# Last attention: Q and K projected once and turned as two half chunks; scores as two 32-partition matmuls

## The chip, the core and the metric

The kernel runs on one core of one Trainium2 chip. A core has five engines with their own instruction queues: TensorE (PE in the profile; its weight loads are PEld), VectorE (DVE), ScalarE (ACT), GpSimd (POOL) and SyncE (SP), which issues most transfers. Matmul results land in PSUM, eight banks of 128 partitions by 512 fp32 columns; everything else is in SBUF. Engines wait for each other by semaphores. The metric is the time of one execution on the device, in microseconds, lower is better.

## What is computed

Eight sequences of 512 tokens and 128 channels pass through eight stages; each adds its output to x after a layer norm. The seventh is a causal attention with 16 heads of 64 channels, in which the scores of all heads are mixed by a small network before the softmax:

```python
qkv = jnp.dot(x, w_qkv).reshape(Bx, Lx, 3, H, D)
q = _apply_rope(q, cos, sin)          # x * cos + _rotate_half(x) * sin
k = _apply_rope(k, cos, sin)          # _rotate_half: concat([-x2, x1])
scores = jnp.einsum('bhid,bhjd->bhij', q, k) * scale
hdn = jax.nn.gelu(jnp.dot(combined, w1) + b1, approximate=False)
scores = scores + kerple[None] + refined
weights = jax.nn.softmax(scores, axis=-1)   # after the causal mask
```

Here `combined` holds, for one query and one key, the scores of the 16 heads and 16 distance terms. All arithmetic of this stage is fp32. The turn (rope) takes the first half x1 and the second half x2 of a head's 64 channels: x1 cos - x2 sin, and x2 cos + x1 sin.

## The kernel before

The sequences run one after the other in a loop on each engine, each a chain of stages that share one big SBUF tile (`arena`), a second one (`mixed_scores`, FREG in the code) and the eight banks. Every engine works through its own list in the order of the code. At the head of a sequence SyncE loads the projection weights of the last attention (`proj`, L336) into the low columns of FREG; they have the whole of the earlier stages to arrive. `b_qs`, a tile of an earlier attention, lies behind them, at column E_PROJ.

The last attention, `mixed_attention` in the lists of the four compute engines, has these parts.

Projection (L1351 to L1363). The weights hold Q, Q with its channels already rotated within each head, K, K rotated, and V. Round n makes 128 channels of Q (even n) or K (odd n) for all 512 tokens, in two banks: the plain and the rotated ones (L1362, L1363). VectorE multiplies them by the cosine and by the signed sine table into `tmp` (L997, L998), GpSimd adds the two (L468) into QT or KT. Two rounds are in flight: TensorE waits for the products of round n - 2 (`e_rope`), VectorE for the sum of round n - 2 (`e_add`). After round 16 come two of the eight value projections (L1368), and the scores wait for the last sum.

Scores (L1376 to L1384), in four blocks of 128 queries; block ib has keys up to its own end, so 128, 256, 384 and 512 columns. Head h reads 64 partitions of QT and KT (the lower half for even h, the upper for odd) and writes one of four banks in turn (`score_bank`). TensorE waits before each pair of heads until ScalarE has copied the heads that held both banks (`e_evac`); each matmul releases ScalarE's copy (L644) by `e_sc`. In the first block the other six value projections follow.

Mixing. When a block's 16 heads are copied, SyncE moves the copies into rows of 8 queries by 16 heads (L363), 16 transfers a block. TensorE then runs the small network on them (L1401 and L1417, with VectorE L1008 and L1022, ScalarE L656, GpSimd L486), ScalarE the exponentials (L661), TensorE transposes the weights (L1433), and ScalarE and VectorE copy those out. The scores of block ib + 1 stand on TensorE between these transposes and the products with V (L1445) and the output matmuls (L1452) of block ib, so the transfer for the next block runs beside those.

The prologue, once, prepares tables on VectorE in a serial chain (`setup`: each operation waits for the one before).

## Time and profile before

| | us |
|---|---|
| median of 3 runs | 5115.35 (5112.52 to 5125.95) |
| profiled execution, span from first to last instruction | 5114.0 |
| TensorE busy in it | 3947.9 (77%) |
| VectorE busy | 2357.7 (46%) |
| ScalarE busy | 1703.0 (33%) |
| GpSimd busy | 979.2 (19%) |

The profile gives no time for the profiled execution beside its span; the median of the runs is 1.35 us above it. How to read it: every fp32 matmul shows as two passes, each with its weight load, so 128 instructions stand as x256. Matmul ends are modelled, so the distance between starts is the safer number. The mean TensorE clock granted over the span is 0.805 of 2.4 GHz; the two levels are 1.2 and 2.4 GHz, shown as 0.50 and 1.00. In a timeline an entry with x4 is a run of four instructions merged, and [0.23 <-PE banks L1383] is the idle time of that engine ahead of it and what ended it.

### The profile page before, as it was taken

Reading aid. Unit: us, or ns where it says so; the run is one execution under the profiler, and the core shown is the slowest. Engines: PE = TensorE matmul, PEld = TensorE weight load, DVE = VectorE, ACT = ScalarE, POOL = GpSimd, SP = SyncE. Lnnn points to the kernel's source line nnn. Section 1 sums busy time; section 2 is a strip of 40 time slices with the busy share of each in tenths; the row PEclk is TensorE's granted clock in tenths of the full one; section 3 lists DMA queues with packets and bytes.
Section 4 is the critical chain, followed back from the end, with each engine's and each line's share of the span. In section 5 each row is a group of like instructions: output and inputs, shape, how many; then the busy total and the mean of one; then the engine's idle time right before and its main releaser. Section 6 shows DMA issues by size and latency. Waiting matters only on the chain.

```text
span 5114.0 us, 56000 instructions
## 1 busy us (share of the span) xinstructions
PE 3947.9 (77%) x19664; PEld 2230.5 (44%) x19664; DVE 2357.7 (46%) x6344; ACT 1703.0 (33%) x3857; POOL 979.2 (19%) x1385
## 2 busy tenths in 40 slices
PE   4688867788677886778866888678886788867888
PEld 2435444354443544435444354443443444434444
DVE  3463534635346443454434544346444454444543
ACT  1224412244122441224412344123441235313253
POOL 1031210311103111032110321104211041110411
PEclk8777977789778897788967889678896788967888
DMA  2101200011000210002100011000110001110011
GB/s 89 14 0 33 39 26 14 0 38 33 26 14 1 41 31 26 14 1 40 30 26 14 3 38 31 26 14 6 36 32 27 10 6 36 32 30 7 6 36 32
DMA packets 94033, 121.90 MB, mean 24 GB/s; under 512 B 22049, under 2 KB 86561, under 8 KB 92322
## 3 DMA queue, kind: packets, MB, share of 16 engines
q1 hardware_dynamic: 89890, 112.72, 10.2%
q0 software_dynamic: 3840, 5.27, 0.6%
q8 instruction: 174, 2.85, 0.2%
q14 instruction: 129, 1.06, 0.1%
HBM read 31.57 MB, written 2.10 MB: 7 GB/s over the span
## 4 chain that ended last, share of the span: by engine, by line
PE 49%; DVE 13%; issue 12%; SPq 8%; ACT 8%; DMA 6%; POOL 3%; POOLq 0%; DVEq 0%; ACTq 0%
SPq L363 7%; PE banks L1401 7%; PE banks L1417 3%; PE banks L1383 3%; PE banks L1445 3%; PE banks L1195 3%; PE banks L1362 2%; PE banks L1363 2%; DMA arena<-mixed_scores 2%; PE banks L1189 2%; DMA e_values<-arena 2%; DMA mixed_scores<-arena 2%; PE banks L1248 2%; PE banks L1236 1%; PE banks L1104 1%
## 5 line engine op out<-in xcount | busy, mean ns | idle before, releaser
L656 ACT ACTIVATE e_hidden<-e_hidden 128x448 f32<-128x448 f32 (+15 forms) x512 | 335.3, 656 | 743.2 <-DVE e_hidden L1008 742.5
L416 POOL TENSOR_TENSOR rstd<-var_plus_eps,constants 128x4 f32<-128x4 f32 x80 | 81.4, 1017 | 2102.0 <-DVE var_plus_eps L766 2102.0
L1008 DVE TENSOR_TENSOR e_hidden<-banks,e_hidden_table 128x448 f32<-128x448 f32 (+15 forms) x512 | 369.0, 721 | 179.1 <-PE banks L1401 177.3
L1401 PE MATMUL banks<-arena,weights_e 128*128 128x256 f32 (+7 forms) x1024 | 364.4, 484 | 57.7 <-DMA arena<-mixed_scores 56.4
L1417 PE MATMUL banks<-e_hidden,weights_e 128*64 128x32 f32 (+15 forms) x2048 | 368.7, 445 | 43.2 <-ACT e_hidden L656 41.3
L486 POOL TENSOR_TENSOR arena<-arena,weights_e 128x160 f32<-128x160 f32 (+7 forms) x256 | 199.3, 778 | 852.2 <-PE banks L1401 851.6
L1401 PE MATMUL banks<-mixed_scores,weights_e 128*128 128x128 f32 (+7 forms) x1024 | 307.0, 438 | 37.4 <-DMA mixed_scores<-arena 31.8
L1104 PE MATMUL banks<-weights_a,x_normed 128*128 128x128 f32 x256 | 78.8, 459 | 286.2 <-DVE x_normed L770 286.2
L1048 DVE TENSOR_TENSOR x<-banks,x 128x128 f32<-128x128 f32 x32 | 9.3, 292 | 595.5 <-PE banks L1452 595.5
L1219 PE MATMUL banks<-e_values,mixed_scores 128*128 128x512 bf16 (+3 forms) x512 | 159.3, 330 | 159.3 <-DMA e_values<-arena 151.7
L1401 PEld LDWEIGHTS banks<-arena,weights_e 128*128 128x128 f32 x1024 | 175.2, 195 | 233.5 <-issue 147.1
L905 DVE TENSOR_REDUCE row_max<-banks 128x1 f32<-128x512 f32 (+3 forms) x512 | 215.1, 483 | 130.6 <-PE banks L1221 128.0
L486 POOL TENSOR_TENSOR mixed_scores<-mixed_scores,weights_e 128x32 f32<-128x32 f32 (+7 forms) x256 | 141.1, 551 | 632.9 <-PE banks L1401 632.9
L529 ACT ACTIVATE x_normed_feature<-banks 128x256 f32<-128x256 f32 x144 | 53.0, 379 | 626.3 <-PE banks L1104 619.6
L590 ACT ACTIVATE arena<-banks 128x512 f32<-128x512 f32 (+3 forms) x512 | 213.1, 437 | 133.8 <-PE banks L1238 122.0
L1401 PEld LDWEIGHTS banks<-mixed_scores,weights_e 128*128 128x128 f32 x1024 | 192.8, 240 | 142.6 <-issue 53.7
L1022 DVE CUSTOM_DVE_ANT_0 arena<-banks,arena 128x160 f32<-128x160 f32 (+7 forms) x256 | 129.8, 507 | 224.6 <-PE banks L1417 224.6
L1383 PE MATMUL banks<-arena 64*128 64x384 f32 (+3 forms) x1024 | 209.0, 531 | 25.2 <-POOL arena L468 8.8
L1417 PEld LDWEIGHTS banks<-e_hidden,weights_e 128*64 128x64 f32 x2048 | 113.4, 151 | 255.5 <-issue 160.9
L1433 PE MATMUL banks<-weights_a,arena 128*128 128x128 f32 x768 | 159.1, 365 | 81.6 <-DVE arena L1037 50.8
L1022 DVE CUSTOM_DVE_ANT_0 mixed_scores<-banks,mixed_scores 128x32 f32<-128x32 f32 (+7 forms) x256 | 95.6, 373 | 232.1 <-PE banks L1417 210.0
L1445 PE MATMUL banks<-mixed_scores,e_values 128*64 128x128 f32 x1536 | 183.4, 402 | 6.5 <-ACT mixed_scores L666 6.5
(280 smaller groups left out, 7912.1 us busy)
## 6 DMA issues: line engine op xcount, KB each, us to landing
mixed_scores<-w_proj_dram SPq DMA_DIRECT2D x8, 2560.0 KB, 10.3
arena<-mixed_scores SPq DMA_DIRECT2D x32, 256.0 KB
arena<-mixed_scores SPq DMA_DIRECT2D x32, 240.0 KB
arena<-mixed_scores SPq DMA_DIRECT2D x32, 224.0 KB
arena<-mixed_scores SPq DMA_DIRECT2D x32, 208.0 KB
mixed_scores<-arena SPq DMA_DIRECT2D x32, 192.0 KB
mixed_scores<-arena SPq DMA_DIRECT2D x32, 176.0 KB
mixed_scores<-arena SPq DMA_DIRECT2D x80, 64.0 KB
```

Source lines behind the costliest of these rows:

```text
L363: sp.dma_start(mixed(ib, g, 0, n), raw_scores(ib)[QROWS * g:QROWS * (g + 1), :, 0:n]).then_inc(e_dma[g // 4], 16)
L486: nc.gpsimd.tensor_tensor(f, f, e_bias_table[:, table_at(ib, g):table_at(ib, g) + w], ALU.add).then_inc(e_fk, 1)
L590: A(b_pT[:, n % 8, 0:w], PS[:, 4 + n % 2, 0:w], ACT.Exp, scale=B_SCALE).then_inc(b_exp, 1)
L656: A(hid, hid, ACT.Gelu).then_inc(e_gelu, 1)
L905: V_.tensor_reduce(mx[:, h:h + 1], PS[:, n % 3, 0:P * (ib + 1)], AX.X, ALU.max).then_inc(b_max, 1)
L1008: V_.tensor_tensor(e_hidden[:, n % 2, :, 0:w], PS[:, k:k + 2, 0:w], e_hidden_table[:, :, at:at + w], ALU.add).then_inc(e_hadd, 1)
L1022: V_.tensor_tensor_reduce(out=f, in0=PS[:, 6 + n % 2, 0:w], in1=f, scale=1.0, scalar=-3e38, op0=ALU.add, op1=ALU.max, accum_out=mx[:, g:g ...
L1219: mm(PS[:, n % 3, 0:P * (ib + 1)], b_qs[:, blk, P * ib:P * (ib + 1)], b_ks[:, 8 * (h % 2) + blk, 0:P * (ib + 1)], start=True, stop=False)
L1383: mm(PS[:, score_bank(h), 0:w], QT[at:at + 64, h // 2, P * ib:P * (ib + 1)], KT[at:at + 64, h // 2, 0:w], start=True, stop=True).then_inc( ...
L1401: ins = mm(PS[:, 2 + 2 * (n % 2) + half, 0:width(ib, g)], W["e_mix_scores"][:, P * half:P * (half + 1)], mixed(ib, g, 0, width(ib, g)), st ...
L1417: ins = mm(PS[at:at + 64, 6 + n % 2, 0:width(ib, g)], W["e_mix_back"][:, P * half + at:P * half + at + 64], e_hidden[:, n % 2, half, 0:wid ...
L1445: ins = mm(o, V[:, jb, 2 * c + a, :], probs_T(ib)[:, jb, :, 2 * c + a], start=jb == 0, stop=jb == ib)
```

## The change

Q and K are projected once: the rotated copies are no longer loaded. The weights are laid out by groups of four heads so that a 128-channel chunk holds the first halves of four heads (32 partitions each) and the next chunk their second halves. A round, of which there are now eight, makes both chunks of a group; VectorE forms four products (first and second chunk, times cosine and times sine), and GpSimd subtracts two for the turned first halves and adds two for the turned second halves. The products go to `tmp` in even rounds and to `e_hidden`, free at that time, in odd ones. The sine table's sign is taken out once in the prologue. The load of the projection weights becomes 16 transfers with runs of 32 channels and one for V. A head's score is the sum of two matmuls over 32 partitions, into the same bank; four heads sit in four partition groups.

```diff
--- before.py
+++ after.py
...
-SETUP_KERPLE, SETUP_DVE = 19, 24
-E_PROJ = 5 * E_HEADS * E_HD
+SETUP_KERPLE, SETUP_DVE = 19, 26
+E_PROJ = 3 * E_HEADS * E_HD
...
+        def rope_products(n):
+
+            return tmp if n % 2 == 0 else e_hidden[:, :, :, :].rearrange("p a b t -> p (a b) t")
+
...
-                sp.dma_start(proj, w_proj[:, :]).then_inc(e_w, 16)
+                n_ch = E_HEADS * E_HD
+                for s in range(2):
+                    to = proj[:, n_ch * s:n_ch * (s + 1)].rearrange("p (u a h d) -> p u a h d", u=4, a=2, h=4)
+                    of = w_proj[:, 2 * n_ch * s:2 * n_ch * s + n_ch].rearrange("p (u h a d) -> p u h a d", u=4, h=4, a=2)
+                    for u in range(4):
+                        for half in range(2):
+                            sp.dma_start(to[:, u, half, :, :], of[:, u, :, half, :]).then_inc(e_w, 16)
+                sp.dma_start(proj[:, 2 * n_ch:], w_proj[:, 4 * n_ch:]).then_inc(e_w, 16)
...
-                    for n in range(16):
-                        pool.wait_ge(e_rope, n + 1)
+                    for n in range(8):
                         dst = QT if n % 2 == 0 else KT
-                        pair = tmp[:, 2 * (n % 2):2 * (n % 2) + 2, :]
-                        nc.gpsimd.tensor_tensor(dst[:, n // 2, :], pair[:, 0, :], pair[:, 1, :], ALU.add).then_inc(e_add, 1)
+                        for half, op in enumerate((ALU.subtract, ALU.add)):
+                            pool.wait_ge(e_rope, 2 * n + half + 1)
+                            turned = rope_products(n)[:, 2 * half:2 * half + 2, :]
+                            nc.gpsimd.tensor_tensor(dst[:, 2 * (n // 2) + half, :], turned[:, 0, :], turned[:, 1, :], op).then_inc(e_add, 1)
...
+            for at in (0, 2 * QUARTER):
+                unsigned = W["e_sin"][at:at + QUARTER, :]
+                setup(V_.tensor_scalar(unsigned, unsigned, -1.0, None, ALU.mult))
...
-                for n in range(16):
+                for n in range(8):
                     dve.wait_ge(e_qk, n + 1)
                     if n >= 2:
-                        dve.wait_ge(e_add, n - 1)
-                    k = 2 * (n % 2)
-                    V_.tensor_tensor(tmp[:, k, :], PS[:, k, :], W["e_cos"], ALU.mult)
-                    V_.tensor_tensor(tmp[:, k + 1, :], PS[:, k + 1, :], W["e_sin"], ALU.mult).then_inc(e_rope, 1)
+                        dve.wait_ge(e_add, 2 * (n - 1))
+                    first, second = PS[:, 2 * (n % 2), :], PS[:, 2 * (n % 2) + 1, :]
+                    turned = rope_products(n)
+                    V_.tensor_tensor(turned[:, 0, :], first, W["e_cos"], ALU.mult)
+                    V_.tensor_tensor(turned[:, 1, :], second, W["e_sin"], ALU.mult).then_inc(e_rope, 1)
+                    V_.tensor_tensor(turned[:, 2, :], second, W["e_cos"], ALU.mult)
+                    V_.tensor_tensor(turned[:, 3, :], first, W["e_sin"], ALU.mult).then_inc(e_rope, 1)
...
-                pe.wait_ge(e_w, 16)
+                pe.wait_ge(e_w, 17 * 16)
                 n_ch = E_HEADS * E_HD
-                for n in range(16):
-
-                    at = 2 * n_ch * (n % 2) + P * (n // 2)
+                for n in range(8):
+
+                    at = n_ch * (n % 2) + 2 * P * (n // 2)
                     k = 2 * (n % 2)
                     if n >= 2:
-                        pe.wait_ge(e_rope, n - 1)
+                        pe.wait_ge(e_rope, 2 * (n - 1))
                     mm(PS[:, k, :], proj[:, at:at + P], XT[:, :], start=True, stop=True)
-                    mm(PS[:, k + 1, :], proj[:, at + n_ch:at + n_ch + P], XT[:, :], start=True, stop=True).then_inc(e_qk, 1)
+                    mm(PS[:, k + 1, :], proj[:, at + P:at + 2 * P], XT[:, :], start=True, stop=True).then_inc(e_qk, 1)
...
-                    mm(PS[:, 4 + r % 2, :], tok(XT, r // 2), proj[:, 4 * n_ch + 512 * (r % 2):4 * n_ch + 512 * (r % 2 + 1)],
+                    mm(PS[:, 4 + r % 2, :], tok(XT, r // 2), proj[:, 2 * n_ch + 512 * (r % 2):2 * n_ch + 512 * (r % 2 + 1)],
...
-                    for h in range(E_HEADS):
-                        n = 16 * ib + h
-                        if n >= 4 and h % 2 == 0:
-                            pe.wait_ge(e_evac, n - 2)
-                        at = 64 * (h % 2)
-                        mm(PS[:, score_bank(h), 0:w], QT[at:at + 64, h // 2, P * ib:P * (ib + 1)], KT[at:at + 64, h // 2, 0:w],
-                           start=True, stop=True).then_inc(e_sc, 1)
+                    for four in range(E_HEADS // 4):
+                        for half in range(2):
+                            for h in range(4 * four, 4 * four + 4):
+                                n = 16 * ib + h
+                                if n >= 4 and half == 0:
+                                    pe.wait_ge(e_evac, n - 3)
+                                at = 32 * (h % 4)
+                                ins = mm(PS[:, score_bank(h), 0:w], QT[at:at + 32, 2 * four + half, P * ib:P * (ib + 1)],
+                                         KT[at:at + 32, 2 * four + half, 0:w], start=half == 0, stop=half == 1)
+                                if half:
+                                    ins.then_inc(e_sc, 1)
```

VectorE at the start of the last attention's projection, before (`tmp` takes the products, `banks` is PSUM, `weights_e` holds the tables):

```order
L997 TENSOR_TENSOR tmp<-banks,weights_e 128x512 [waits e_qk]
L998 TENSOR_TENSOR tmp<-banks,weights_e 128x512
L997 TENSOR_TENSOR tmp<-banks,weights_e 128x512 [waits e_qk]
L998 TENSOR_TENSOR tmp<-banks,weights_e 128x512
L997 TENSOR_TENSOR tmp<-banks,weights_e 128x512 [waits e_add,e_qk]
```

The same place in the changed kernel:

```order
L1013 TENSOR_TENSOR tmp<-banks,weights_e 128x512 [waits e_qk]
L1014 TENSOR_TENSOR tmp<-banks,weights_e 128x512
L1015 TENSOR_TENSOR tmp<-banks,weights_e 128x512
L1016 TENSOR_TENSOR tmp<-banks,weights_e 128x512
L1013 TENSOR_TENSOR e_hidden<-banks,weights_e 128x512 [waits e_qk]
```

One wait for TensorE (`e_qk`) now stands ahead of four products instead of two; the list has as many products as before, in eight rounds.

TensorE from the end of the projection into the first block's scores, before (L1368 value projections, L1383 scores; `arena` holds QT and KT):

```order
L1363 MATMUL banks<-x_normed_feature,mixed_scores 128x512
L1368 MATMUL banks<-mixed_scores,x_normed_feature 128x512 x2
L1383 MATMUL banks<-arena 128x128 [waits e_add,e_rope]
L1383 MATMUL banks<-arena 128x128 x3
L1383 MATMUL banks<-arena 128x128 [waits e_evac]
L1383 MATMUL banks<-arena 128x128
```

The same place in the changed kernel:

```order
L1381 MATMUL banks<-x_normed_feature,mixed_scores 128x512
L1386 MATMUL banks<-mixed_scores,x_normed_feature 128x512 x2
L1403 MATMUL banks<-arena 128x128 [waits e_add,e_rope]
L1403 MATMUL banks<-arena 128x128 x7
L1403 MATMUL banks<-arena 128x128 [waits e_evac] x4
L1403 MATMUL banks<-arena 128x128 x4
```

A pair of heads behind one wait for ScalarE becomes four first halves with a wait each, followed by four second halves without one; the heads' release of ScalarE (`e_sc`) is on the second halves.

## Rows read from the trace of the kernel before

**Rows 1.** The page's chain that ended last, share of the span by line.
```profile
SPq L363 7%; PE banks L1401 7%; PE banks L1417 3%; PE banks L1383 3%; PE banks L1445 3%; PE banks L1195 3%; PE banks L1362 2%; PE banks L1363 2%; DMA arena<-mixed_scores 2%; PE banks L1189 2%; DMA e_values<-arena 2%; DMA mixed_scores<-arena 2%; PE banks L1248 2%; PE banks L1236 1%; PE banks L1104 1%
```

**Rows 2.** Timeline of a steady projection round: start, length, engine, line, tiles, [idle <-releaser].
```profile
366.36 1.02 PE L1362 MATMUL banks<-x_normed_feature,mixed_scores 128*128 128x512 f32 x2
366.56 0.69 DVE L997 TENSOR_TENSOR tmp<-banks,weights_e 128x512 f32<-128x512 f32 x1 [0.43 <-PE banks L1363]
...
367.17 0.68 DVE L998 TENSOR_TENSOR tmp<-banks,weights_e 128x512 f32<-128x512 f32 x1
...
367.93 1.27 POOL L468 TENSOR_TENSOR arena<-tmp 128x512 f32<-128x512 f32 x1 [0.45 <-DVE tmp L998]
368.07 1.02 PE L1362 MATMUL banks<-x_normed_feature,mixed_scores 128*128 128x512 f32 x2
```

**Rows 3.** Timeline, first sum, value copy, last sum, first scores, later value projections.
```profile
359.34 1.27 POOL L468 TENSOR_TENSOR arena<-tmp 128x512 f32<-128x512 f32 x1 [7.24 <-DVE tmp L998]
...
384.58 0.60 ACT L637 ACTIVATE e_values<-banks 128x512 f32<-128x512 f32 x1 [30.39 <-PE banks L1368]
385.09 1.26 POOL L468 TENSOR_TENSOR arena<-tmp 128x512 f32<-128x512 f32 x1 [0.45 <-DVE tmp L998]
...
386.50 0.71 PE L1383 MATMUL banks<-arena 64*128 64x128 f32 x8 [1.10 <-POOL arena L468]
...
391.00 7.61 PE L1368 MATMUL banks<-mixed_scores,x_normed_feature 128*128 128x512 f32 x12
```

**Rows 4.** Groups by line: tiles, shapes, count, busy us, mean ns, idle before.
```profile
L455 POOL TENSOR_TENSOR arena<-arena 128x512 f32<-128x512 f32 x64 | 128.2, 2003 | 251.1 <-DVE arena L982 222.5 <-ACT arena L627 27.4 <-ACT arena L628 1.2
```

**Rows 5.** Timeline of ScalarE: four score copies, in blocks of each width.
```profile
438.07 1.23 ACT L644 ACTIVATE mixed_scores<-banks 128x256 f32<-128x256 f32 x4 [0.22 <-PE banks L1383]
...
486.20 1.64 ACT L644 ACTIVATE arena<-banks 128x384 f32<-128x384 f32 x4 [0.23 <-PE banks L1383]
...
555.46 2.06 ACT L644 ACTIVATE mixed_scores<-banks 128x512 f32<-128x512 f32 x4 [0.23 <-PE banks L1383]
...
1023.27 0.79 ACT L644 ACTIVATE arena<-banks 128x128 f32<-128x128 f32 x4 [0.24 <-PE banks L1383]
```

**Rows 6.** Groups by line and shape: the score copies, mean length of one.
```profile
L644 ACT ACTIVATE mixed_scores<-banks 128x512 f32<-128x512 f32 x128 | 66.1, 597 | 9.2 <-PE banks L1383 9.2
...
L644 ACT ACTIVATE arena<-banks 128x384 f32<-128x384 f32 x128 | 53.8, 489 | 13.4 <-PE banks L1383 12.4
...
L644 ACT ACTIVATE mixed_scores<-banks 128x256 f32<-128x256 f32 x128 | 41.0, 382 | 14.6 <-PE banks L1383 13.8
...
L644 ACT ACTIVATE arena<-banks 128x128 f32<-128x128 f32 x128 | 25.4, 277 | 14.1 <-PE banks L1383 14.1
```

**Rows 7.** Timeline of TensorE: first mixing matmuls of the second and fourth block.
```profile
445.64 1.35 PE L1401 MATMUL banks<-arena,weights_e 128*128 128x160 f32 x8 [1.40 <-DMA arena<-mixed_scores]
...
576.35 2.45 PE L1401 MATMUL banks<-arena,weights_e 128*128 128x416 f32 x3 [2.19 <-DMA arena<-mixed_scores]
```

**Rows 8.** Stretches: start:end, length, busy by engine, granted clock, DMA share, GB/s.
```profile
357.90:386.30 28.40, 27.50 (x65) 11.66 (x63) 20.61 (x32) 1.19 (x2) 20.25 (x17) 1.00 0.00 1
...
431.60:439.30 7.70, 7.53 (x41) 4.20 (x42) 0.19 (x1) 5.68 (x17) 0.00 (x0) 0.70 0.01 2
...
1021.70:1031.90 10.20, 8.81 (x45) 4.29 (x45) 0.00 (x0) 6.81 (x23) 0.38 (x4) 1.00 0.04 6
386.40:399.30 12.90, 11.54 (x45) 5.80 (x45) 0.00 (x0) 6.93 (x23) 0.43 (x4) 0.74 0.03 5
```

**Rows 9.** Groups by line: all score matmuls, two passes each.
```profile
L1383 PE MATMUL banks<-arena 64*128 64x384 f32 (+3 forms) x1024 | 209.0, 531 | 25.2 <-POOL arena L468 8.8 <-ACT arena L644 8.2 <-ACT mixed_scores L644 6.8
```

**Rows 10.** Timeline of SyncE's queue: issue of the projection weights, then the next.
```profile
677.58 0.36 SPq L336 DMA_DIRECT2D mixed_scores<-w_proj_dram  x1
793.88 4.07 SPq L323 DMA_DIRECT2D mixed_scores<-arena  x6
```

**Rows 11.** Timeline of VectorE in the prologue: one operation of its chain.
```profile
25.75 0.49 DVE L720 TENSOR_SCALAR weights_c<-weights_c,prologue_small 128x512 f32<-128x512 f32 x1
```

More of the change, by code:

```diff
@@ L370, in sequence @@
                     sp.wait_ge(e_pv, 2 * TT)
-                    sp.wait_ge(e_w, 16)
+                    sp.wait_ge(e_w, 17 * 16)
                 else:
@@ L378, in sequence @@
                 if last < 7:
-                    sp.wait_ge(e_w, 16)
+                    sp.wait_ge(e_w, 17 * 16)
                 sp.wait_ge(sequence_ended, 4)
```

## The prediction

> **What bounds the kernel now.** I read the chain that ended last first: its longest entries are the transfers of the last attention and that stage's matmuls [rows 1]. So I went to the two places of the last attention that the diff touches, in the timeline, and asked at each which engine is awaited.
>
> The projection of Q and K runs in 16 rounds, and a round is set by TensorE. From one L1362 matmul to the same point a round later 1.71 us pass (366.36 to 368.07); VectorE waits 0.43 us for the matmul at the start of each round, GpSimd 0.45 us for VectorE [rows 2]. From the first sum's start to the last one's end 386.35 - 359.34 = 27.0 us pass, and the score matmuls wait for that end [rows 3].
>
> The scores are set by a ring through TensorE, four PSUM banks and ScalarE. ScalarE copies four heads, then idles 0.22 to 0.24 us for TensorE, at every width [rows 5]: it has emptied the banks and the next pair of heads is not ready. The first matmul after a boundary then waits 1.40 us (second block) or 2.19 us (fourth) for the copied scores' transfer, after TensorE has done all it had [rows 7]. So the end of the last copy, plus a fixed transfer, sets the start of each later block: the scores are on the path, though TensorE has PV work beside the transfer.
>
> **Projection: fewer matmuls.** 32 matmuls become 16, VectorE keeps 32 products, GpSimd 16 sums. A round of the new kind has two matmuls (1.71 us as now), four products and two sums. Products start 0.61 us apart (366.56, 367.17) [rows 2], so 2.44 us a round; two sums of 1.27 us are 2.54 us. VectorE and GpSimd are nearly level, TensorE has 0.7 us to spare. The first sum can start where it does now, 359.34, since two matmuls and two products still come first [rows 3]. Sixteen sums at 1.22 (VectorE's pace) to 1.27 us, the last one whole, end at 378.9 to 379.7 instead of 385.09 + 1.26 = 386.35: **6.7 to 7.5 us** saved a sequence, I take **7.0**. The last sum's latency stays as it is.
>
> The sums could slow when VectorE never pauses: one kind of GpSimd product takes 2.00 us on average beside VectorE's scans [rows 4], against 1.27 us for the sums here. But a sum already overlaps the next round's two products (367.93 to 369.20, against 366.56 + 1.71 = 368.27 on) and takes 1.27 us [rows 2], and the products keep their operands, one bank and one table. I leave the price at 1.27; the bound is a rival.
>
> **Scores: two matmuls instead of one, and a longer ring.** Let d be one copy (0.28, 0.38, 0.49, 0.60 us for 128 to 512 columns) [rows 6], a the pitch of copies, from a run of four (a = (2.06 - 0.60)/3 = 0.49 at 512; 0.38, 0.28, 0.17 below) [rows 5], m one score matmul of that width: a 512-column projection matmul takes 0.86 us (1.71/2) [rows 2], so 0.86, 0.65, 0.43, 0.21 by columns. The period of four heads today is the run plus the idle after it: 2.29, 1.87, 1.45, 1.03 us [rows 5]. A pair starts when ScalarE has copied the second head of the pair that held its banks, so the period should be a + d + m + c. Then c = 0.34, 0.35, 0.36, 0.37: the same at four widths, so the ring is understood.
>
> The change holds the semaphore back to the second half, and TensorE takes its queue in order: four first halves, each waiting for its own bank, stand ahead of the first second half (the order rows of the change). The fourth waits until ScalarE has copied all four heads. ScalarE gets nothing until then, and the period becomes 3a + d + m + c: **2a longer**, 0.34, 0.56, 0.76, 0.98 us. Each block has three such periods. Its first group of four starts m later as well, both halves coming before the first copy.
> - Fourth block: 3 x 0.98 + 0.86 = 3.8 us.
> - Third: 3 x 0.76 + 0.65 = 2.9 us, up to 3.6 at half clock, since the scores of blocks two and three begin there (0.70 granted over the second's) [rows 8]. I take 3.2.
> - Second: 3 x 0.56 + 0.43 = 2.1, up to 2.5; I take 2.3.
> - First block: what follows is TensorE's own value projections, so the last matmul counts, not the last copy: 2m + 4a = 0.43 + 0.68 = 1.1 us.
>
> Together **10.4 us** a sequence (9.9 to 11.0). That supposes four 32-row matmuls run side by side. The trace shows two 64-row ones doing so: 1024 of a mean 531 ns are busy for 209 us, not 544 [rows 9].
>
> The Trainium skill ("TensorE: Matmul & The Clock Gate", measured speedup vs the span model) gives 3.07 times for four row tiles, not four. By it a full group's two halves would take 1.3 times as long, an estimate of 10 us more over eight sequences; no row of this kernel shows four tiles.
>
> **TensorE's clock at the first scores.** In the projection it stays at 2.4 GHz (1.00 granted over 28.4 us) [rows 8]. In the new order its last matmuls (round eight and two value projections) are released by round six's products, near 357.98 + 6 x 2.45 = 372.7 by the same pace, and take 3.5 us; then it idles until about 379.3, some 3 us against 1.10 now [rows 3], and the 32-row scores that follow are sparser. First scores to first mixing matmul takes about 10.2 us in a sequence where the clock stays up and 12.9 us in one where it falls to 1.2 GHz for a time (0.74 granted on average) [rows 8]. I expect such a fall in a little over half of the sequences: **+1.5 us** a sequence (0 to 2.7).
>
> The Trainium skill (same page, HAM oscillation) says that bursts of matmuls parted by waits fall to the slow level each time. By that all eight would lose the 2.7 us, 22 us instead of 12; the rows show falls in some sequences only.
>
> **Covered or small.** One transfer of the projection weights becomes 17 with runs of 128 bytes. They are issued at 677.58; SyncE's next issue is at 793.88 [rows 10], and Q and K need them later still. At 0.7 us an issue (six small ones take 4.07 us) [rows 10] that is 12 us inside 116 us: nothing, unless the transfers themselves take over 100 us. Two sign flips join the prologue's serial VectorE chain: two at 0.49 us (the row beside is wider) [rows 11], +1.0 us once. `b_qs`, which moves to lower columns of the same tile, keeps its size and its issues: nothing.
>
> **Sum.** A sequence: -7.0 + 10.4 + 1.5 = +4.9 us; eight give 39, the prologue 1: **+40 us**. On the profiled 5114.0 us that is 5154 us; the median of the runs is 1.35 us above the profile, so **5155 us**, 0.8% slower. Its own range: -7.5 + 9.9 + 0 = +2.4 (5135) to -6.7 + 11.0 + 2.7 = +7.0 (5172), to 5182 with the 10 us of packing.
>
> **Rivals.**
> 1. The projection gains nothing: with TensorE two thirds busy the clock falls to 1.2 GHz, a round takes 3.42 us and eight of them 27.4, as now. For it: blocks two and three start their scores at the slow level after sparse work. Against: there TensorE did far less. It gives 5155 + 56 = 5211 us; with the sums at 2.00 us instead, 16 x 2.00 = 32, 5 us over now, it would be 5155 + 96 = 5251. Chance 0.08.
> 2. Four tiles don't run side by side. In pairs, each group's second halves trickle in m apart (0.86 against copies of 0.49): about 0.4 us a period and another m per block at 512 columns, less below, 5 us a sequence, 5195 us. One at a time would be over 5400. For it: no row shows four; against: two run without loss. Chance 0.07.
> 3. Faster: TensorE lets a second half pass a first half that still waits for its bank. Then each head has its own ring, d + 2m + c: 0.60 + 1.72 + 0.35 = 2.67 against 2.29 at 512 columns, and level at 128. The scores then cost some 4 us a sequence, less than the 7.0 saved: 5115 - 24 + 1, about 5094 us. It decides as soon as the scores cost under 7 us. Against: the third value projection stands behind the waiting first scores now; its bank is emptied at 384.58 + 0.60 = 385.18, TensorE idles till 386.50, and it starts at 391.00, after all the scores [rows 3]. Chance 0.05.
> 4. The gain is full, the clock never falls and the ring stays a little shorter: +1.5 us a sequence, 5128 us. Chance 0.07.
>
> **How the numbers follow.** The forecast holds 0.73. A measurement tells about 0.3%, 15 us, from no change: faster is below 5100 (rival 3, 0.05), the same up to 5131 (rival 4 and a little of the forecast, 0.08), slower above (0.87). The range runs from 5130 to 5200, taking in rival 2 by pairs, and leaves rivals 1 and 3 and the ends out.
>
> **What would show it.** Right: 20 us from the first sum's start to the last one's end, products 0.61 us apart without a pause, score copies in fours with idle before each near 0.6 to 1.2 us, and blocks two to four beginning 2 to 4 us later after their transposes. Wrong: idle ahead of the fours no longer than now (rival 3), score matmuls in twos (rival 2), or a granted clock below 1.00 inside the projection (rival 1).

## The result: 1.1% slower, and the profile after

The changed kernel takes 5180.5 us in the median of four runs, the kernel before 5120.6 us, measured beside it: ratio 1.0111, 95% interval 1.0093 to 1.0129. The profiled execution spans 5179.2 us against 5114.0, 65.2 us more; the granted clock over the whole span is 0.796 against 0.805. The forecast was 5155 us, slower, with a range up to 5200.

The projection is as short as hoped. The timeline of its rounds (start, length, engine, line, tiles, idle before and releaser), to be read against [rows 2, 3]:

```profile
364.87 2.51 POOL L480 TENSOR_TENSOR arena<-tmp 128x512 f32<-128x512 f32 x2 [7.34 <-DVE tmp L1014]
...
367.33 2.51 POOL L480 TENSOR_TENSOR arena<-e_hidden 128x512 f32<-128x512 f32 x2
...
368.30 0.68 DVE L1013 TENSOR_TENSOR tmp<-banks,weights_e 128x512 f32<-128x512 f32 x1
...
368.44 1.12 PE L1380 MATMUL banks<-x_normed_feature,mixed_scores 128*128 128x512 f32 x2 [0.41 <-DVE e_hidden L1016]
...
368.90 0.68 DVE L1014 TENSOR_TENSOR tmp<-banks,weights_e 128x512 f32<-128x512 f32 x1
...
382.08 2.52 POOL L480 TENSOR_TENSOR arena<-e_hidden 128x512 f32<-128x512 f32 x2
...
384.75 0.99 PE L1403 MATMUL banks<-arena 32*128 32x128 f32 x16 [3.04 <-POOL arena L480]
```

From the first sum's start to the last one's end 382.08 + 2.52 - 364.87 = 19.73 us pass, where 27.0 did [rows 3]. VectorE's products follow each other at 0.6 us and GpSimd's sums at 1.23 us without a pause; now TensorE is the one that waits in each round (0.41 us in the line shown). The last line shows the price at the end: TensorE stands idle for 3.04 us, 1.10 before, until the last sum lets it begin the scores.

The scores are where the time went. ScalarE's score copies, four to a line, one line for a group of each width (the first width twice, at the higher and at the lower clock), answer to [rows 5]:

```profile
1671.66 0.79 ACT L656 ACTIVATE arena<-banks 128x128 f32<-128x128 f32 x4 [0.59 <-PE banks L1403]
1673.34 0.79 ACT L656 ACTIVATE arena<-banks 128x128 f32<-128x128 f32 x4 [0.90 <-PE banks L1403]
...
1720.30 1.21 ACT L656 ACTIVATE mixed_scores<-banks 128x256 f32<-128x256 f32 x4 [1.33 <-PE banks L1403]
...
1774.26 1.64 ACT L656 ACTIVATE arena<-banks 128x384 f32<-128x384 f32 x4 [1.01 <-PE banks L1403]
...
1846.93 2.06 ACT L656 ACTIVATE mixed_scores<-banks 128x512 f32<-128x512 f32 x4 [1.23 <-PE banks L1403]
```

The four copies themselves take what they did; the idle time before each group has grown from 0.22 to 0.24 us to 0.59 to 1.33 us. A period (copies and idle) is 1.38 or 1.69, 2.54, 2.65 and 3.29 us; in the last three widths it is the same in all eight sequences. The windows (start:end, length, busy time of PE, PEld, DVE, ACT and POOL, granted clock, DMA share, GB/s) show the clock: inside the projection, from the first scores to the first mixing matmul in the first two sequences, and over the second block's scores, as [rows 8]:

```profile
365.00:384.60 19.60, 14.43 (x30) 4.82 (x28) 17.73 (x30) 1.19 (x2) 19.60 (x17) 1.00 0.00 0
...
384.70:399.30 14.60, 13.63 (x76) 7.79 (x76) 0.00 (x0) 6.72 (x22) 0.38 (x4) 0.65 0.03 6
...
1029.70:1044.40 14.70, 13.63 (x76) 7.74 (x76) 0.00 (x0) 6.75 (x23) 0.44 (x4) 0.65 0.03 6
...
431.70:442.80 11.10, 10.65 (x71) 8.38 (x72) 0.14 (x1) 5.44 (x17) 0.00 (x0) 0.50 0.01 1
```

The projection runs at the higher level throughout. The first scores, which kept it in six of eight sequences before, lose it in all eight now; the second block's scores stay at the lower one from end to end, again in all eight, where 0.70 was granted before in the first sequence.

The following table holds means over the eight sequences, read from the starts in the timelines: from a sequence's first projection matmul to its first score matmul, and in each of the four blocks from the first score matmul to the first mixing matmul, in us. The last column is the sum of the four blocks. The experiments below have their rows in it too.

| kernel | to first scores | block 1 | block 2 | block 3 | block 4 | four blocks |
|---|---|---|---|---|---|---|
| before | 32.80 | 10.59 | 13.96 | 19.08 | 24.48 | 68.1 |
| after | 25.01 | 14.37 | 17.28 | 22.09 | 28.66 | 82.4 |
| *experiments* | | | | | | |
| second halves left out | 24.95 | 12.34 | 13.96 | 19.62 | 25.84 | 71.8 |
| projected twice | 32.86 | 13.79 | 17.27 | 22.08 | 29.27 | 82.4 |
| pairs, four banks | 25.01 | 14.17 | 17.27 | 20.41 | 27.11 | 79.0 |
| pairs, six banks | 24.97 | 11.00 | 13.95 | 18.99 | 25.04 | 69.0 |
| values early | 24.91 | 9.99 | 17.29 | 22.91 | 29.07 | 79.3 |
| six banks, values early | 25.04 | 7.86 | 13.62 | 18.58 | 24.77 | 64.8 |
| before, six banks | 32.96 | 9.06 | 13.00 | 18.11 | 23.76 | 63.9 |

The change gains 7.8 us a sequence in the projection and loses 14.3 in the scores; the other stretches of a sequence add 1.0 us. Eight times 7.5 is 60 us, and the first projection matmul comes 5.4 us later (359.69 us against 354.25): 65 us, the difference of the spans.

### The profile page after: what moved, and what is told of

Same layout as the page of the kernel before. It is cut to its first block, busy times and chain, and to the rows that moved or that the text cites. A ratio compares the mean times of both kernels' runs of the same rounds, so it can differ in the third digit from the quotient of the medians.

```text
span 5179.2 us, 57578 instructions
## 1 busy us (share of the span) xinstructions
PE 3961.1 (76%) x20408; PEld 2290.9 (44%) x20432; DVE 2350.8 (45%) x6346; ACT 1700.3 (33%) x3857; POOL 976.0 (19%) x1385
## 4 chain that ended last, share of the span: by engine, by line
PE 48%; DVE 13%; issue 12%; SPq 8%; ACT 7%; DMA 6%; POOL 6%; POOLq 0%; DVEq 0%; ACTq 0%
SPq L374 8%; PE banks L1423 7%; PE banks L1403 6%; POOL arena L480 3%; PE banks L1439 3%; PE banks L1467 3%; PE banks L1213 2%; DMA arena<-mixed_scores 2%; PE banks L1207 2%; DMA e_values<-arena 2%; DMA mixed_scores<-arena 2%; PE banks L1266 2%; PE banks L1254 1%; PE banks L1122 1%; PE banks L1237 1%
## 5 line engine op out<-in xcount | busy, mean ns | idle before, releaser
L1403 PE MATMUL banks<-arena 32*128 32x256 f32 (+3 forms) x2048 | 310.1, 579 | 40.4 <-POOL arena L480 24.3
L1237 PE MATMUL banks<-e_values,mixed_scores 128*128 128x128 bf16 (+3 forms) x488 | 152.0, 331 | 159.6 <-DMA e_values<-arena 151.8
L1403 PEld LDWEIGHTS banks<-arena 32*128 32x128 f32 x2048 | 194.5, 251 | 149.2 <-issue 55.9
```

What stands on the lines that cost most here:

```text
L1237: mm(PS[:, n % 3, 0:P * (ib + 1)], b_qs[:, blk, P * ib:P * (ib + 1)], b_ks[:, 8 * (h % 2) + blk, 0:P * (ib + 1)], start=True, stop=False)
L1403: ins = mm(PS[:, score_bank(h), 0:w], QT[at:at + 32, 2 * four + half, P * ib:P * (ib + 1)], KT[at:at + 32, 2 * four + half, 0:w], start=ha ...
```

## The experiments

**The second half left out.** Does the loss come from the second matmul or from 32-row matmuls as such?

```diff
-                    for four in range(E_HEADS // 4):
-                        for half in range(2):
-                            for h in range(4 * four, 4 * four + 4):
...
+                    for h in range(E_HEADS):
...
+                        mm(PS[:, score_bank(h), 0:w], QT[at:at + 32, 2 * (h // 4), P * ib:P * (ib + 1)],
+                           KT[at:at + 32, 2 * (h // 4), 0:w], start=True, stop=True).then_inc(e_sc, 1)
```

> The second half of every score is left out (one 32-partition matmul per head, four to a group, each waiting for its own bank), so the outputs lack it; the projection is that of the changed kernel. Theory: the change gained about 7.8 us per sequence in the projection and lost about 14 us in the four score phases, by the second matmul behind the wait of the fourth bank. Without the second matmul the groups of four copies come back to near the 0.8 to 2.3 us they took before the change, the projection's gain stays, and the time is 5060 to 5085 us, 35 to 60 below the kernel before. Rival: the projection gains nothing that reaches the end; then about 5125. Rival: 32-row matmuls are slow in themselves, whatever their number; then the groups stay at 1.7 to 3.3 us and the time near 5180.

5088.5 us, ratio 0.9921 (0.9905 to 0.9938): faster than before by 38 us, 3.5 us above the expected range. The trace is of the slowest of its four runs, 5101 us. The score phases fall from 82.4 to 71.8 us and the projection keeps its 7.8 us, so the loss is the second matmul's. That the score phases don't come back to 68.1 is the clock. ScalarE's copies of the last block in two sequences, and the windows over the same scores:

```profile
2447.18 7.95 ACT L656 ACTIVATE mixed_scores<-banks 128x512 f32<-128x512 f32 x16 [0.45 <-PE banks L1401]
...
3077.63 2.07 ACT L656 ACTIVATE mixed_scores<-banks 128x512 f32<-128x512 f32 x4 [0.69 <-PE banks L1401]
```

```profile
3072.77:3085.20 12.43, 11.76 (x37) 7.10 (x38) 0.00 (x0) 8.92 (x18) 0.00 (x0) 0.50 0.00 1
2446.00:2455.10 9.10, 8.43 (x39) 4.51 (x40) 0.00 (x0) 8.65 (x18) 0.00 (x0) 1.00 0.01 2
```

At 2.4 GHz, which one sequence keeps over the whole block, ScalarE copies sixteen heads without a gap; at 1.2 GHz, which four sequences have over the whole block, it waits 0.69 us in every group and the scores take 3.3 us more. Granted over the whole span is 0.781 (0.786 or 0.787 in the other three runs), the lowest of all kernels, with the fewest matmuls (19408 in the profile, 20408 in that of the changed kernel).

**The projection undone.** The scores of the changed kernel, the projection in sixteen rounds.

```diff
-  for n in range(8):    # one matmul a half; four products, two sums a round
...
+  for n in range(16):   # own half times cos, other half times sin
...
+      mm(PS[:, k, :], proj[:, own:own + P], XT[:, :], start=True, stop=True)
+      mm(PS[:, k + 1, :], proj[:, other:other + P], XT[:, :], start=True, stop=True).then_inc(e_qk, 1)
```

> The scores of the changed kernel, but the projection in the 16 rounds of the kernel before (every half projected twice, two products and one sum a round). Theory: the whole gain of 7 to 8 us per sequence goes back, first sum to last sum end about 27 us, and the time is 5180 + 62 = about 5242 us (5230 to 5250). Rival: the shorter projection only moves a wait; then the time stays at 5180. If TensorE no longer waits several us before the first scores, the granted clock in the first scores should be full again in some sequences, which would take up to 2 us per sequence off (5226).

5241.8 us, as the theory had it: the score phases stay at 82.4 us, the way to the first scores goes from 25.0 back to 32.9. GpSimd's first and last sum of the first sequence, then TensorE's first scores and ScalarE's score copies:

```profile
361.15 1.27 POOL L480 TENSOR_TENSOR arena<-tmp 128x512 f32<-128x512 f32 x1 [7.34 <-DVE tmp L1014]
...
388.01 1.26 POOL L480 TENSOR_TENSOR arena<-tmp 128x512 f32<-128x512 f32 x1 [0.45 <-DVE tmp L1014]
```

```profile
389.42 0.73 PE L1402 MATMUL banks<-arena 32*128 32x128 f32 x16 [1.10 <-POOL arena L480]
...
391.51 0.78 ACT L657 ACTIVATE arena<-banks 128x128 f32<-128x128 f32 x4 [0.59 <-PE banks L1402]
393.01 0.79 ACT L657 ACTIVATE arena<-banks 128x128 f32<-128x128 f32 x4 [0.72 <-PE banks L1402]
394.69 0.78 ACT L657 ACTIVATE arena<-banks 128x128 f32<-128x128 f32 x4 [0.90 <-PE banks L1402]
```

The sums span 388.01 + 1.26 - 361.15 = 28.1 us. On the clock the expectation was half wrong: TensorE idles 1.10 us before these scores, as it did before the change, and the clock still falls in all eight sequences. It only falls later: the first period of four is still 1.38 us in seven sequences, where that held in two of the changed kernel, and the later ones go to 1.5 and 1.68. So the idle time ahead is not the whole cause; on four banks the new scores themselves don't hold the clock.

**Order and banks.** In the first of two runs the heads go in pairs (two first halves, their two second halves) on the same four banks, in the second also over six banks in turn.

```diff
-                    for four in range(E_HEADS // 4):
+                    for pair in range(E_HEADS // 2):
...
                         for half in range(2):
-                            for h in range(4 * four, 4 * four + 4):
+                            for h in range(2 * pair, 2 * pair + 2):
```

The second run has these lines as well:

```diff
-            return (6, 7, 0, 1)[h % 4]
+            return (6, 7, 0, 1, 2, 3)[h % 6]
...
+                        if ib and pair == 2:
+                            pe.wait_ge(e_ptc, sum(dve_copies(i) for i in range(ib)))
...
-                                if n >= 4 and half == 0:
-                                    pe.wait_ge(e_evac, n - 3)
+                                if pair >= 3 and half == 0:
+                                    pe.wait_ge(e_evac, n - 5)
```

The two added banks hold transposed weights of the block before; the third pair waits until these are copied out.

> The changed kernel with the scores in pairs of heads (two first halves, their two second halves, then the next two heads), but still on four banks: it separates the order from the number of banks, which the run with six banks changed together. Theory: on four banks the ring stays; in place of two more copies a group of four now waits for one more matmul length (0.21, 0.43, 0.64, 0.86 us by width at full clock, twice that at half clock): 1.24, 1.88, 2.52 and 3.16 us at full clock, 1.76 and 2.55 us in the first two widths at half clock, against 1.68, 2.54, 2.65 and 3.29 in the changed kernel. That is within 1 us per sequence, 5170 to 5185 us. Rival: the order alone made the gain of the run with six banks; then about 5070 us and groups of 0.7 to 2 us. If TensorE let the next pair's first halves pass a waiting second half, the groups would also be shorter than the theory by up to half a us.

5159.7 us, ratio 1.0076 (1.0058 to 1.0093), below the expected range. ScalarE's groups in the four widths:

```profile
2297.72 0.79 ACT L656 ACTIVATE arena<-banks 128x128 f32<-128x128 f32 x4 [0.80 <-PE banks L1403]
...
2346.67 1.21 ACT L656 ACTIVATE mixed_scores<-banks 128x256 f32<-128x256 f32 x4 [1.33 <-PE banks L1403]
...
4960.53 1.64 ACT L656 ACTIVATE arena<-banks 128x384 f32<-128x384 f32 x4 [0.49 <-PE banks L1403]
...
5031.99 2.06 ACT L656 ACTIVATE mixed_scores<-banks 128x512 f32<-128x512 f32 x4 [0.60 <-PE banks L1403]
```

2.13 and 2.66 us in the wide blocks, not 2.52 and 3.16: the expectation counted one copy too many. A first half starts when its own bank is read, and the second head's copy passes under the first head's matmul, so a period is d + 2m + c = 0.60 + 1.72 + 0.34 = 2.66 us at 512 columns and 0.49 + 1.30 + 0.35 = 2.14 at 384, in the prediction's letters. In the second block, at half clock, nothing is gained, and in the first 0.2 us. The order was worth about 20 us of the loss.

The expectation named a sign of another kind: groups shorter by up to half a us if the next pair's first halves pass a waiting second half. They do. In the fourth block of the second sequence (starts in the trace, from the block's first score matmul; the halves are told apart by the semaphores they wait for and release) the third head's first half starts at 3.64 us, the second head's second half, which stands ahead of it in the program, at 4.12; that one was waiting for its own 32 partitions, where the second head's first half ran until then. A half that waits for a bank is not passed: in the changed kernel, at the same place, the fourth first half starts at 4.13 us and the first second half at 4.14. The formula d + 2m + c doesn't need the passing, and what it is worth by itself is not shown.

> The changed kernel with scores in pairs of heads (two first halves, then their two second halves) over six PSUM banks in turn instead of four heads over four banks. Theory: the loss is the ring of copy, wait, two matmuls and the copy again over four banks; with three pairs of banks ScalarE always has a filled bank, and a group of four copies takes what the copies themselves need (0.68, 1.11, 1.53, 1.96 us by width) or, at half clock, four matmul lengths (0.86 and 1.7 us in the first two widths). That is 12 to 17 us per sequence less than the changed kernel: 5045 to 5085 us, under both kernels. Rival: the second matmul costs TensorE time of its own that no bank hides (pairs not side by side); then groups stay over 2.5 us in the last two widths and the time at 5150 or more.

5068.5 us, ratio 0.9886 (0.9870 to 0.9903): faster than both kernels, with the same matmuls.

```profile
1009.88 2.15 ACT L656 ACTIVATE arena<-banks 128x128 f32<-128x128 f32 x10 [0.29 <-PE banks L1406]
...
1054.74 3.07 ACT L656 ACTIVATE mixed_scores<-banks 128x256 f32<-128x256 f32 x10 [0.17 <-PE banks L1406]
...
1103.14 6.24 ACT L656 ACTIVATE arena<-banks 128x384 f32<-128x384 f32 x16 [2.25 <-PE banks L1406]
...
4943.83 7.95 ACT L656 ACTIVATE mixed_scores<-banks 128x512 f32<-128x512 f32 x16 [1.31 <-PE banks L1406]
```

In the wide blocks sixteen copies now follow each other without a gap. The second matmul costs nothing there once the ring through the banks is cut, except in a block's first group. The two banks more were worth 91 us by the medians, 97 by the ratios, the two having run in different sets, each with the kernel before beside it.

**Six banks in the kernel before.** How much of that belongs to the change?

```diff
-            return (6, 7, 0, 1)[h % 4]
+            return (6, 7, 0, 1, 2, 3)[h % 6]
...
-                        if n >= 4 and h % 2 == 0:
-                            pe.wait_ge(e_evac, n - 2)
...
+                            if pair >= 3:
+                                pe.wait_ge(e_evac, n - 5)
```

> The kernel before (each half projected twice, one 64-partition matmul per score) with its scores in pairs over six banks. It prices the ring of four banks in the kernel before. Theory: its groups of four fall from 1.02, 1.45 to 1.96, 1.88 and 2.30 us to what the copies need (0.68, 1.1, 1.5 and 1.95), about 1.4 us per block and 5 to 6 us per sequence: 5070 to 5082 us, and the changed kernel on six banks (5068) is then ahead only by a part of its shorter projection. Rival: the ring cost the kernel before nothing that reached the end; then 5115 to 5125, and the whole 112 us between the changed kernel on four and on six banks was the change's own cost.

5081.7 us, ratio 0.9925 (0.9908 to 0.9942). The ring cost the kernel before 0.75% as well:

```profile
4168.10 2.83 ACT L644 ACTIVATE arena<-banks 128x128 f32<-128x128 f32 x16 [0.95 <-PE banks L1387]
...
4327.02 7.95 ACT L644 ACTIVATE mixed_scores<-banks 128x512 f32<-128x512 f32 x16 [0.45 <-PE banks L1387]
```

With six banks in both, the change wins 8.0 us a sequence up to the first scores and loses 5.1 in the score phases (69.0 against 63.9): its ratio is 0.4% lower (13 us by the medians), the intervals just apart and the two in different sets, where on four banks it was 1.1% behind.

**The value projections ahead of the scores.** Six of eight stood behind the first scores, in part at half clock (0.71 granted from 390.0 to 399.3 us, in the first sequence), and the first mixing matmul waits for them. In this run three go among the projection's rounds and five behind them, into TensorE's idle time.

```diff
+      if n in (2, 4, 6):
+          values(n // 2 - 1)
...
-  values(0)
-  values(1)
+  for r in range(3, 8):
+      values(r)
...
   scores(0)
-  for r in range(2, 8):
-      values(r)
```

> The changed kernel with all eight value projections ahead of the first scores (three among the projection rounds, five after them) instead of two ahead and six behind, and ScalarE's copies of them in the same order. It fills the 3 us in which TensorE waits for the last sums. Theory: the clock fell at the first scores because TensorE had stood idle before them; with the gap filled the granted clock stays 1.0 there, a group of four copies in the first width takes 1.37 us instead of 1.68, and the 8 us of value projections at half clock no longer stand between the scores and the first mixing matmul: 4 to 5 us per sequence, 5140 to 5160 us. Rival: the clock falls there for another reason (32-row matmuls of 128 columns are too little work for it); then the first groups stay at 1.68 us; the move of the values alone still gives about 3 us per sequence, 5155 to 5165.

5147.3 us on four banks, ratio 1.0057 (1.0038 to 1.0076). Two groups of first-block copies of the last sequence, and two of the third:

```profile
4851.71 0.79 ACT L656 ACTIVATE arena<-banks 128x128 f32<-128x128 f32 x4 [0.59 <-PE banks L1403]
...
4854.46 0.79 ACT L656 ACTIVATE arena<-banks 128x128 f32<-128x128 f32 x4 [0.59 <-PE banks L1403]
```

```profile
1660.29 0.79 ACT L656 ACTIVATE arena<-banks 128x128 f32<-128x128 f32 x4 [0.59 <-PE banks L1403]
1661.97 0.79 ACT L656 ACTIVATE arena<-banks 128x128 f32<-128x128 f32 x4 [0.89 <-PE banks L1403]
```

TensorE now idles 0.03 to 0.12 us before these scores. In four sequences the clock stays up through all four groups, in the other four it falls ahead of the last one. With 3.0 us of idle time ahead it mostly fell in the first period, with 1.1 us mostly in the second. So both count here: the idle time sets when the clock falls, and with hardly any idle time it still falls in half of the sequences. Block 1 takes 10.0 us instead of 14.4 (of these 4.4 us 3.1 are left over the four blocks, mostly because block 3 stays at half clock throughout in two sequences, 25.2 us), and the transfer of the scores is now what the first mixing matmul waits for:

```profile
4859.46 1.89 PE L1420 MATMUL banks<-mixed_scores,weights_e 128*128 128x32 f32 x8 [4.84 <-DMA mixed_scores<-arena]
```

> Six banks by pairs and the early value projections together. Theory: the two gains lie in different stretches and add: 5068 less 25 to 35, that is 5033 to 5045 us. Rival: with the shorter score phase the score transfers of the first block end the wait, and little of the second gain is left: 5055 to 5068.

5043.7 us, ratio 0.9856 (0.9836 to 0.9877): 25 us less than with six banks alone by the medians, 15 by the ratios, the two having run in different sets. The gains add: the score phases go from 69.0 to 64.8 us. Now the first block's sixteen copies have no gap either:

```profile
4756.91 2.93 ACT L656 ACTIVATE arena<-banks 128x128 f32<-128x128 f32 x16
```

Nor does the clock fall under these scores, in any of the eight sequences; with six banks alone, and 3.0 us of idle time ahead, it fell in all eight. The windows over the second sequence's first scores, six banks alone and then with the values early:

```profile
1007.20:1011.50 4.30, 4.26 (x65) 4.17 (x65) 0.00 (x0) 2.72 (x14) 0.37 (x4) 0.60 0.02 4
```

```profile
1008.90:1012.30 3.40, 3.33 (x64) 3.10 (x64) 0.00 (x0) 3.21 (x16) 0.38 (x4) 1.00 0.02 5
```

On six banks it was enough to fill the idle time; on four it was not.

**Weights and sine rows laid out before the launch.** One load of 1.5 MB in place of 17, no sign turned at the start; by itself, and on top of the run before.

```diff
...
-  for u in range(4):
-      for half in range(2):
-          sp.dma_start(to[:, u, half, :, :], of[:, u, :, half, :]).then_inc(e_w, 16)
+  sp.dma_start(proj, w_proj[:, :]).then_inc(e_w, 16)
```

> The changed kernel with the projection weights and the sine rows laid out before the launch: one load of 1.5 MB instead of 17, and no sign turned on VectorE at the start. Theory: about 2.8 us of the start go (the two sign flips 1.1, the rest a later e weight load and what follows), the first sequence starts its projection 3 to 5 us earlier and nothing else changes: 5174 to 5178 us. Rival: the 17 loads with their short runs also slow the later sequences (the copies of the scores share the queues); then 10 us or more less, under 5170.

5173.6 us, ratio 1.0100 (1.0083 to 1.0117), which overlaps the changed kernel's interval.

> As the run with six banks and early values, with the projection weights and the sine rows laid out before the launch as well. Theory: the 5 to 7 us at the start and nothing else: 5028 to 5040 us. Rival: no difference that can be measured from the run without it.

5032.9 us, ratio 0.9833 (0.9817 to 0.9849), the fastest kernel here, 1.7% under the kernel before; the interval overlaps that of the run without the layout. Both pairs point the same way, by 7 and 11 us, but neither is settled. The first projection matmul starts at 356.0 to 359.7 us in the seven profiles with 17 loads (mean 357.2) and at 353.2 to 357.8 in the four with one (mean 355.0): 2 us for the start, and a scatter as large. The rest lies along the sequences. Outside the way to the first scores and the four blocks, a sequence takes 533.8 to 535.4 us by the means of the seven profiles with 17 loads, and 532.8 to 533.2 by those of the four with one. Part of that stands right beside the loads: from their issue to SyncE's next issue 116.18 to 116.61 us pass, against 115.47 to 115.95. So the 17 loads do seem to take some 0.5 to 1.5 us a sequence, although nothing waits for them; single sequences scatter by more than that, and what they slow is not shown.

## Why the prediction came out right, and which terms were off

The direction and its cause were right: the projection's gain is smaller than what the scores lose, because the semaphore moved behind the second half. The time lay 25 us above the forecast. 5 of these are the kernel before, which took 5120.6 us beside the changed one, where the forecast started from 5115.35. That the range held the time is in part luck: the forecast's own terms ended at 5172 us, or 5182 with the 10 us of packing, and the room up to 5200 was there for rival 2; neither the packing nor the rival came. The terms, per sequence:

| term | predicted | measured |
|---|---|---|
| projection | -7.0 | -7.8 |
| first block, clock included | 1.1 + 1.5 | 3.8 |
| second block | 2.3 | 3.3 |
| third block | 3.2 | 3.0 |
| fourth block | 3.8 | 4.2 |
| elsewhere in the sequence | 0 | 1.0 |
| once, at the start | 1.0 | 5.4 |

- **Projection.** The new length was right (19.73 us, taken 20.0). The old one was read in the first sequence, one of the short ones: 27.0 us there, 28.1 in the run with sixteen rounds, and the mean way to the first scores is 32.80 us.
- **The ring.** 3a + d + m + c gave 2.63 and 3.27 us for the wide blocks, and 2.65 and 3.29 were measured. Four 32-row matmuls run side by side as two 64-row ones did. In the fourth block of the second sequence the four tiles of the first group start within 0.02 us of each other, and their next passes at 0.53 to 0.55, 0.96 to 0.98 and 1.39 to 1.41 us; two 64-row tiles of the kernel before had 0.54, 0.96 and 1.39. Rival 2 falls. By the Trainium skill ("TensorE: Matmul & The Clock Gate", measured speedup vs the span model) a group's halves would have been 1.3 times as long, an estimate of 0.26 us at 512 columns. The trace does not agree: the periods leave room for 0.02. (The prediction's 10 us for this is what the first group of each block would add, 0.3 x 2 x 2.15 x 8; the three periods behind it would have added another 0.3 x 3 x 2.15 x 8 = 15 us.)
- **The order.** Rival 3, a second half that passes a waiting first half, falls too: ScalarE's idle time grew, and the first second half starts 0.01 us behind the fourth first half. (Its sum, 5115 - 24 + 1, is 5092 us, not 5094; nothing hangs on it.) Its formula, d + 2m + c, came true to 0.02 us where the program was written in that order.
- **The clock at the first scores: the mis-sized term.** I gave a fall a little over half of the sequences; it came in all eight, and 3.8 us in the first block are 1.2 more than 1.1 + 1.5. A fall costs more than the 2.7 us of the prediction, too: where the clock falls in the first period the block takes 14.6 us, 4.5 more than the 10.09 of a sequence that kept it before, and the ring is 1.1 of that. (Two sequences had fallen before, so the mean moved by less.) Of the argument, idle time ahead and sparser scores, the first part was shown by filling the idle time; that the scores count is shown on four banks only.
- **The second block: the step that failed.** It was sized with the period at 2.4 GHz (2.01 us), with half clock in its first group alone. The clock stayed at 1.2 GHz from the first matmul to the last, the period was 2.54, and 3.3 us were lost instead of 2.3. Before, it rose in mid-block (0.70 granted). Over six banks it did so again, with the same matmuls (0.64 to 0.71 granted over these scores). The length of the waits alone is not what put it off: with the second halves left out the period was 1.69 us, shorter than the 1.97 of the kernel before at half clock, and the clock stayed at 0.50 in all eight sequences. What does put it off stays open. In the fourth block one sequence begins at half clock and takes 30.1 us; without it the loss is 4.0.
- By the Trainium skill (same page, HAM oscillation, and the section after it, psum-queue depth-cycling) bursts of matmuls parted by waits lose the clock again and again. The trace agrees in the first block, where all eight sequences lose it: 3.8 - 1.1 = 2.7 us each come near the 22 us that the prediction named for this. It does not bear it out behind that: in the second block the clock doesn't go up and down but stays at 0.50, with matmuls in flight for 10.65 of 11.10 us, and in the fourth, on the same ring, it is 1.00 in six sequences of eight.
- **The start.** 1.0 us was the two sign flips alone. The profiles with and without the 17 loads differ by about 2 us there; most of the rest of the 5.4 looks like scatter in the stages ahead, since the other kernels with the same start come 2 to 4 us earlier.
- **Rivals 1 and 4.** The granted clock in the projection is 1.00, and sums of 1.23 us never slowed: rival 1 falls. Rival 4 needed a clock that never falls. The cover of the 17 loads held in that nothing waits for them at the projection; that they cost nothing is doubtful, by the means above, and the 1.0 us elsewhere in the sequence, put at nothing, may be theirs.

## What to carry to other kernels

When an operation is split in two, look at what stands in the engine's queue between the halves: here four waits for banks lay ahead of the first second half, and the same matmuls in another order, over six banks, took 2.2% less time. A gain on the critical path is safest where the next stage is not a ring: first cut the ring, then price the change, since with six banks the change that had cost 1.1% was ahead. And a shorter stage leaves an engine idle at its end; what runs right behind may pay for it in clock, and work from further back can fill it.

## What the runs showed of the hardware that was not expected

- TensorE can be busy nearly all the time and stay at 1.2 GHz: 0.50 granted over the second block's scores, with matmuls in flight for 10.65 of 11.10 us (their ends are modelled), and 0.50 over 11.76 busy of 12.43 us where the second halves were left out. That last block of the same kernel ran at 1.00 in another sequence, with 8.43 of 9.10 us busy.
- Taking matmuls away lowered the clock: 0.781 to 0.787 granted over the span with half of the score work left out, 0.793 to 0.797 with all of it, 0.800 to 0.805 with all of it, six banks and the idle time filled (the fastest kernel).
- Four 32-row matmuls side by side cost no more than two of 64 rows: periods of 2.65 and 3.29 us against 2.63 and 3.27 worked out without any loss.
- A matmul that waits for its own 32 partitions is passed by a later one on free partitions (3.64 us against 4.12, in pairs on four banks); one that stands behind a wait for a bank is not (4.14 behind 4.13, in the changed kernel).
